# Layer 1 of a graph network: node-tile steps spread over other edge groups, sigmoid taken from tanh, one addition moved

**Profile.** The page is one execution under the profiler, slowest core; times in us unless marked ns, Lnnn a source line. Parts: engine busy times, 40 slices in busy tenths (PEclk is TensorE's granted clock), DMA queues, the critical chain, the costliest instruction groups (busy, mean ns, idle before and its releaser), DMA issues.

```text
span 8326.8 us, 100500 instructions
## 1 busy us (share of the span) xinstructions
PE 5223.1 (63%) x26618; PEld 3269.6 (39%) x26618; DVE 4887.7 (59%) x10772; ACT 1084.3 (13%) x3101; POOL 5215.2 (63%) x5570
## 2 busy tenths in 40 slices
PE   6447430355554554668888888867767767566665
PEld 1001000233443343445445455445545555445454
DVE  8999980344544544665555555547777776444443
ACT  0000000000110110112222322211111111001010
POOL 1778776777777777665454544445555554677775
PEclk9999999866666666678787877757777777556555
DMA  5000001222222222242222222432222224333335
GB/s 195 4 4 2 4 4 29 64 60 57 62 63 57 62 62 57 55 62 70 58 65 61 65 61 63 56 54 50 52 49 50 51 50 45 82 95 92 95 94 63
DMA packets 522656, 483.22 MB, mean 58 GB/s; under 512 B 350752, under 2 KB 429918, under 8 KB 520670
## 3 DMA queue, kind: packets, MB, share of 16 engines
q0 software_dynamic: 225280, 329.68, 19.6%
q1 hardware_dynamic: 284310, 144.74, 7.1%
q10 hardware_dynamic: 13000, 8.00, 0.3%
HBM read 405.94 MB, written 76.11 MB: 58 GB/s over the span
## 4 chain that ended last, share of the span: by engine, by line
PE 27%; POOL 24%; issue 18%; DMA 14%; DVE 14%; DVEq 2%; ACT 1%; SPq 0%; ACTq 0%; POOLq 0%; another core or an unknown queue 0%
POOL common L612 9%; POOL slots_src L581 8%; POOL slots_dst L581 6%; DVE sums L1279 4%; DMA late<-slots_dst 4%; PE psum L912 4%; PE psum L911 4%; PE psum L1077 3%; DVE late L1349 3%; DMA late<-in_attrs 3%; PE psum L918 3%; DMA common<-table,late 3%; PE psum L1066 2%; DMA common<-table,common 2%; PE psum L948 2%
## 5 line engine op out<-in xcount | busy, mean ns | idle before, releaser
L918 PE MATMUL psum<-common 128*125 128x160 f32 (+1 forms) x5472 | 1471.7, 433 | 2202.1 <-DVE sums L1279 1909.1
L612 POOL DMA_INDIRECT common<-table,late x1824 | 1736.4, 952 | 1271.0 <-DVEq L1439 634.5
L612 POOL DMA_INDIRECT common<-table,common x1824 | 1775.4, 973 | 1068.3 <-issue 518.1
L918 PEld LDWEIGHTS psum<-common 128*125 128x125 f32 (+1 forms) x5472 | 1198.7, 268 | 2536.3 <-DVE sums L1279 2000.8
L1279 DVE TENSOR_TENSOR sums<-sums,psum 125x160 f32 (+2 forms) x3648 | 1161.4, 318 | 389.8 <-PE psum L918 110.6
L581 POOL DMA_INDIRECT slots_src<-late x784 | 880.1, 1123 | 275.1 <-issue 230.9
L581 POOL DMA_INDIRECT slots_dst<-late x784 | 759.2, 968 | 266.3 <-issue 215.0
L1296 DVE TENSOR_TENSOR common<-common,iota_row 128x100 f32<-128x100 f32 x456 | 119.3, 262 | 1155.0 <-DMA common<-table,common 1121.9
L883 PE MATMUL psum<-sums,upto_b 128*128 128x504 bf16 x392 | 235.5, 601 | 493.5 <-DVE sums L1204 493.5
L1445 DVE TENSOR_TENSOR late<-common,psum 128x256 f32<-128x256 f32 x228 | 96.1, 421 | 725.1 <-PE psum L1077 725.1
L1296 DVE TENSOR_TENSOR late<-late,iota_row 128x128 f32<-128x128 f32 (+1 forms) x456 | 126.3, 277 | 672.5 <-DMA common<-table,late 639.8
(11 more groups left out here) (221 smaller groups left out, 8067.9 us busy)
## 6 DMA issues: line engine op xcount, KB each, us to landing
late<-slots_dst SPq DMA_DIRECT2D x152, 420.0 KB, 3.4
slots_dst<-late SPq DMA_DIRECT2D x1, 32025.0 KB, 92.4
common<-table,common POOLq DMA_INDIRECT x1824
common<-table,late POOLq DMA_INDIRECT x1824
late<-in_attrs SPq DMA_DIRECT2D x49, 544.0 KB, 5.1
slots_src<-late POOLq DMA_INDIRECT x784
slots_dst<-late POOLq DMA_INDIRECT x784
common<-slots_src SPq DMA_DIRECT2D x152, 36.0 KB
```

Of the source, the lines that this page charges most:

```text
L612: pool.indirect_dma_start(out=rows_x[:, s, t, :], out_offset=None, in_=table[layer], in_offset=bass.IndirectOffsetOnAxis(ap=rec[:, third, ...
L918: last = mm(o[0:high, :], hot[:, s, t, 0:high], rows_x[:, s, t, :], start=opens, stop=True, skip_group_check=True)
```

**Timings so far.**

| what | value |
|---|---|
| time, median of 3 runs | 8357.26 us (8315.5 to 8406.54) |
| profiled execution | 8328.54 us, span 8326.8 us |
| busy in the span: PE, DVE, ACT, POOL | 5223.1, 4887.7, 1084.3, 5215.2 us |
| Silu of the groups (L795), first to last start | 3701.5 to 5430.5 us |
| its table loads; Sigmoid's (L818); the root's (L707) | 48, 25, 25 of 1.283 us |
| a turn at a clock near full | 62.52 us (4246.11 to 4308.63) |
| Silu to Silu, plain group, granted clock 1.00 | 5.74 us (4424.57 to 4430.31) |
| Silu to Silu, plain group, granted clock 0.50 | 8.84 us (4465.64 to 4474.48) |
| Silu to Silu over the mixing, granted clock 1.00 | 9.69 us (4430.31 to 4440.00) |

**Computes.**

```python
h = relu(layernorm(x))
x = x + L1(h, node_vec1, src, dst, edge_attr_4, edge_attr_64)
# L1
hid = silu(edge_scalars @ fc_w1 / sqrt(64))
w = hid @ fc_w2 / sqrt(64)                    # 224 weights an edge
mid = messages(w, h[src], edge_attr)          # products, for each edge
agg = segment_sum(mid, dst, num_segments=N) / 4
pre = (h @ sc) * a + (agg @ lin2) * a         # a = node_vec1, one number a node
out = concat(silu(pre[:, :64]), sigmoid(pre[:, 64:96]) * pre_v)
```

**Change tried.** In layer 1, sigmoid(y) becomes (tanh(y/2) + 1)/2: ScalarE takes tanh with half the node scale (a new array half_a), copies the vectors with the same half scale, and VectorE multiplies by gate + 1. The node tile's steps move: staging into group 1 ahead of that group's Silu, transposes to groups 1 and 2, copies to 2 and 3, mixing to 3, gates to 4, the clearing of the sums to 5, the new rows and their moments to the start of VectorE's group 5, the root into group 6 ahead of its Silu, the normalised rows behind that Silu, with the store ahead of the last two writes. VectorE's addition of a group's fourth tile moves ahead of the last four message products.

```diff
-                    def hidden(i, g, more):
+                    def hidden(i, g, more, between=None):
...
                             stage_wide(third % SLOTS, s, n)
+                        if between:
+                            between()
                         act.wait_ge(hid_ready, n + 1)
                         wait_for(act, w_ready, n)
                         activation(hid, bank(3, 0, 2 * P), ACT.Silu, scale=.125).then_inc(hid_copied, 1)
...
                         for g in range(TURN):
+                            def between():
+                                if cur and g == 1:
+                                    stage(i, tile, edges)
+                                if cur and g == 6:
+                                    norm_root(i, 1)
                             if edges:
-                                hidden(i, g, not (last and g == TURN - 1))
+                                hidden(i, g, not (last and g == TURN - 1), between)
...
-                            if g == 1:
-                                stage(i, tile, edges)
-                            if g == 3:
+                            if g == 2:
                                 spread_low(i)
-                            if g == 5:
+                            if g == 3:
                                 spread_high(i)
-                            if g == 7:
+                            if g == 4:
                                 o = bank(7, rows=NT)
                                 act.wait_ge(n_mixed, i + ranks)
                                 activation(gate[0:NT, 0:S], o[:, 0:S], ACT.Silu, scale=st_a[0:NT, 0:1])
-                                activation(gate[0:NT, S:96], o[:, S:96], ACT.Sigmoid, scale=st_a[0:NT, 0:1])
-                                activation(fin[0:NT, 96:192], o[:, 96:192], ACT.Copy, scale=st_a[0:NT, 0:1]).then_inc(n_gated, 1)
-                            if g == 8:
-                                norm(i, 1, tile)
+                                activation(gate[0:NT, S:96], o[:, S:96], ACT.Tanh, scale=st_a2[0:NT, 0:1])
+                                activation(fin[0:NT, 96:192], o[:, 96:192], ACT.Copy, scale=st_a2[0:NT, 0:1]).then_inc(n_gated, 1)
+                            if g == 5:
+                                empty(i)
+                            if g == 6:
+                                norm_rows(i, 1, tile)
...
+                def norm_root(i, lag):
+                    act.wait_ge(n_moments, i + (ranks + 1 - lag))
+                    activation(root[0:NT, :], inverse[0:NT, :], ACT.Sqrt).then_inc(n_ready, 1)
...
+                            if cur and g == 1:
+                                turn_low(i)
                             if cur and g == 2:
-                                turn_low(i)
-                            if cur and g == 4:
                                 turn_high(i)
-                            if cur and g == 6:
+                            if cur and g == 3:
                                 pe.wait_ge(mix_ready, layer + 1)
                                 mixing(i)
...
                         if at:
                             add(n - 2, at, 2)
+                            add(n - 2, at, 3)
                         weigh(pieces[:, :, 0:1, :], rv[:, :, 0:1, :], 160, 1)
                         weigh(pieces[:, :, 4:6, :], rv[:, :, 1:3, :], 160, 2)
                         weigh(pieces[:, :, 1:3, :], rv[:, :, 1:3, :], 192, 2)
                         weigh(pieces[:, :, 3:4, :], rv[:, :, 0:1, :], 192, 1).then_inc(msg_ready, 1)
-                        if at:
-                            add(n - 2, at, 3)
...
-                            if cur and g == 8:
+                            if cur and g == 5:
                                 dve.wait_ge(n_gated, i)
                                 vecs = three(fin[0:NT, 96:192])
-                                tt(vecs, vecs, repeat(gate[0:NT, S:96].rearrange("p (o n) -> p o n", o=1), 1, 3), ALU.mult
-                                   ).then_inc(n_scaled, 1)
+                                stt(vecs, repeat(gate[0:NT, S:96].rearrange("p (o n) -> p o n", o=1), 1, 3), 1.0, vecs, ALU.add, ALU.mult
+                                    ).then_inc(n_scaled, 1)
...
+                                new_stats(i + ranks)
...
-                            if cur and g == 8:
-                                new_stats(i + ranks)
```

More of the change, by code:

```diff
@@ L79, in program @@
         scale_a = sb("scale_a", NTILES)
+        half_a = sb("half_a", NTILES)
         w_ss = sb("w_ss", S * V)
@@ L191, in program @@
         st_a = area.take(1)
+        st_a2 = area.take(1)
         g_lo = area.take(PER * P)
@@ L653, in _ @@
             scale_outer(0)
+            act.wait_ge(loaded, 64)
+            nc.scalar.mul(half_a[0:NT, :], scale_a[0:NT, :], .5)
             act.wait_ge(centred, 1)
@@ L682, in stage @@
                         copy(st_a[0:NT, :], scale_a[0:NT, bass.ds(tile, 1)])
+                        copy(st_a2[0:NT, :], half_a[0:NT, bass.ds(tile, 1)])
                     copy(st_x[0:NT, :], x[0:NT, bass.ds(tile * F, F)]).then_inc(n_staged, 1)
@@ L694, in spread_low, with empty @@
                     copy(h_t[0:V, NT:2 * NT], bank(7, 3 * P, 3 * P + NT, V)).then_inc(n_low, 1)
+                def empty(i):
                     copy(sums[:, bass.ds((i - 1) * (PER * F), PER * F)], repeat(zeros[:, 0:1], 1, PER * F)).then_inc(n_emptied, 1)
@@ L702, in spread_high, with norm_rows @@
                          ).then_inc(n_high, 1)
-                def norm(i, lag, tile):
+                def norm_root(i, lag):
                     act.wait_ge(n_moments, i + (ranks + 1 - lag))
                     activation(root[0:NT, :], inverse[0:NT, :], ACT.Sqrt).then_inc(n_ready, 1)
+                def norm_rows(i, lag, tile):
                     act.wait_ge(n_ready, i * 3 + (3 * (ranks - lag) + 1))
                     activation(bias[0:NT, :], less_mean[0:NT, :], ACT.Copy, scale=root[0:NT, 0:1]).then_inc(n_ready, 1)
-                    copy(x[0:NT, bass.ds(tile * F, F)], x_new[0:NT, :])
+                    if layer != 0:
+                        act.wait_ge(table_written, i * 16 + (TABLES[layer] - 16 * lag))
+                    act.wait_ge(n_ready, i * 3 + (3 * (ranks - lag) + 2))
+                    activation(h_new[0:NT, :], x_new[0:NT, :], ACT.Relu, bias=bias[0:NT, 0:1], scale=root[0:NT, 0:1]).then_inc(n_ready, 1)
                     if layer == 0:
@@ L713, in norm @@
                     else:
-                        act.wait_ge(table_written, i * 16 + (TABLES[layer] - 16 * lag))
-                    act.wait_ge(n_ready, i * 3 + (3 * (ranks - lag) + 2))
-                    activation(h_new[0:NT, :], x_new[0:NT, :], ACT.Relu, bias=bias[0:NT, 0:1], scale=root[0:NT, 0:1]).then_inc(n_ready, 1)
+                        act.wait_ge(n_ready, i * 3 + (3 * (ranks - lag) + 3))
+                        act.dma_start(rows_of(table[layer + 1], tile), h_new[0:NT, :]).then_inc(table_written, 16)
+                    copy(x[0:NT, bass.ds(tile * F, F)], x_new[0:NT, :])
                     activation(h[0:NT, bass.ds(tile * F, F)], x_new[0:NT, :], ACT.Relu, bias=bias[0:NT, 0:1],
                                scale=root[0:NT, 0:1]).then_inc(n_rows, 1)
-                    if layer != 0:
-                        act.wait_ge(n_ready, i * 3 + (3 * (ranks - lag) + 3))
-                        act.dma_start(rows_of(table[layer + 1], tile), h_new[0:NT, :]).then_inc(table_written, 16)
                 wait_for(act, n_rows, ranks)
@@ L744, in turn @@
                             spread_low(i)
+                            empty(i)
                             spread_high(i)
                         if prev:
-                            norm(i, 2, old)
+                            norm_root(i, 2)
+                            norm_rows(i, 2, old)
                         if cur:
@@ L803, in turn @@
                         for g in range(TURN):
+                            def between():
[3 more added lines that the diff above has]
+                                    norm_root(i, 1)
                             if edges:
-                                hidden(i, g, not (last and g == TURN - 1))
+                                hidden(i, g, not (last and g == TURN - 1), between)
+                            else:
+                                between()
                             if not cur:
                                 continue
-                            if g == 1:
-                                stage(i, tile, edges)
+                            if g == 2:
+                                spread_low(i)
                             if g == 3:
-                                spread_low(i)
-                            if g == 5:
                                 spread_high(i)
-                            if g == 7:
+                            if g == 4:
                                 o = bank(7, rows=NT)
```

**Effect.** Faster: a run takes 4.3% less time than it did.

The changed kernel takes 8013.23 us (median of 4 runs, 7991.15 to 8079.89) against 8377.69 us of the kernel before (4 runs, 8315.5 to 8406.54): a ratio of 0.957, 95% interval 0.953 to 0.962. In the two profiles the span goes from 8326.8 to 7989.4 us, that is by 337.4 us.

What follows compares the result with a forecast made beforehand. Layer 1's loop was taken as a ring of engines carried mostly by TensorE. 4.91 - 0.5 + 1.3 + 1.8 = 7.5 us a turn, times 24 turns, gave 180 us saved: 8178 us, range 8105 to 8285.

Steps and rivals of the forecast that it cites:

- The wait at the turn's start: Layer 1, turn's start: TensorE's 4.91 us idle behind ScalarE's wait for moments should vanish, less about 0.5 us.
- The clock behind the gap: Layer 1, behind TensorE's gap: one group slow at half clock, 1.22 us per matmul pair for 0.70; 1.8 us a turn.
- The moved addition: Layer 1, plain groups: earlier fourth addition frees 0.26 us in about eight groups, only at full clock; 1.3 us a turn.
- Sigmoid from tanh: Layer 1, ScalarE: sigmoid's table loads go, but the Silu after them waited for TensorE anyway; gain nothing.
- The root's and Silu's table loads in group 6: Layer 1, ScalarE's gap of group 6: loads barely fit; with VectorE's loop start they cost about 0.5 us.
- The strongest way to the other side: Layer 1: denser TensorE gets half clock, 76 more groups slow, 236 us against 180, 8413 us; slower 0.03.

**Why the prediction was wrong.**

The direction was right, the size was half: 180 us forecast, 364 measured, and 8013.23 us lies under the range of 8105 to 8285. (The 8357.3 us known ahead less 180 is 8177, for the 8178 that was put down.) Layer 1's edge loop goes in turns of nine groups of edges, each of which also finishes one tile of nodes. Of the 331.7 us that the loop lost in the profiles, about 141 came from the schedule itself and about 190 from the granted clock of TensorE. The clock's falls had cost the kernel before about 148 us behind the idle gap at each turn's start and about 68 us in the mixing (the ten matmuls that finish the node tile); the changed kernel has some 26 us of falls left. The forecast sized the schedule well and the clock badly.

**The wait at the turn's start.** TensorE idled there for 4.91 us, since ScalarE first had to wait for the moments of the new rows and to normalise them. The forecast took these 4.91 us a turn off the path, less 0.5. Measured: with the gap's idle time filled by products of no use, so that the clock behind it stayed full, a turn of the kernel before took 60.5 us; the changed kernel's takes 54.6. So the schedule alone, gap and moved addition together, is worth 5.9 us a turn, or 141 us in 24; the forecast's terms for the two came to 4.91 - 0.5 + 1.3 = 5.7. With moments, root and normalised rows put back behind the last group, and all else as in the changed kernel, the time was 8284.2 us: 271 of the 364 us gained were lost again. That is the main cause: one wait of ScalarE for the moments of the new rows, with the next turn's copy queued behind it, cost its own length and the clock behind it.

**The clock behind the gap: the step that failed.** The forecast said that the gap "leaves one group slow behind it", and counted 1.8 us a turn. In fact the clock falls to 0.50 (1.2 GHz) in the gap and in 17 of the 23 turns that begin with it stays there over one to three following groups: in one turn 8.63, 8.83 and 7.76 us where full clock gives 5.73, and that turn takes 69.0 us. In the other six the first group behind the gap alone is slowed, to 7.0 or 7.1 us; if nothing else disturbs it such a turn takes 62.5, and with the gap filled 60.5. All told these falls cost about 148 us, where the forecast counted 24 x 1.8 = 43. The changed kernel's Silus ran at a mean clock of 0.98 against 0.79. The turns of 68.5 us in the mean against the 62.5 of the turn that was read closely, both noted ahead of the forecast, already held 6 us a turn of falls of both kinds; the sum was built from the turn near full clock and put little of the difference down to the gap. The Trainium skill's TensorE: Matmul & The Clock Gate (Part 1: The HAM clock gate) puts it so: "the default state is throttled, and activity releases the throttle." At the gap the runs agree: 4.29 us of identity products in it, whose result nothing uses, made the kernel before faster, 8212.6 us against 8360.0 for the unfilled one beside it. The falls in the mixing, told next, came while TensorE was busy, and there the measurement decides.

**The clock in the mixing.** The forecast had no term for it. Before, in 12 of 24 turns the clock fell while TensorE was busy with the ten mixing products, and the mixing interval, the next group and the gap took 11.3, 8.8 and 13.0 us for 9.7, 5.6 and 11.4, some 6 us a turn and about 68 us in all. In the changed kernel no fall begins there. What starts these falls stays open: they came in 13 turns when only the addition was put back (8104.7 us, 91 more than the changed kernel, of which 34 are longer groups at full clock), and in 17 when the gap of the kernel before was filled. Neither the length of a gap nor the amount of work sorts these runs.

**The moved addition.** The forecast gave it 0.26 us a plain group: with VectorE's last addition late, a group's second scatter started 0.58 us behind the hidden product, and it was to start 0.32 us behind it. It measured 0.13: 5.73 to 5.60 us at full clock. The 0.32 us was a distance to the start of a weight load, the 0.58 one to the start of a matmul. Matmul to matmul, the distance is 0.58 with the addition late and 0.53 with it early, and the scatter's first pair then takes 0.30 us instead of 0.38, which makes up the 0.13. That the total of 1.3 us a turn came near the 1.4 that the late addition cost in the changed kernel is luck: some 0.6 us of it is the groups' 0.13, the other 0.8 comes from a second use of the addition that the forecast missed: the staging ahead of group 1's Silu waits for it, and with the addition late that group takes 7.07 us instead of 6.11.

**Sigmoid from tanh.** Forecast as nothing, and so it was: with sigmoid back the kernel took 8006.6 us, against 8013.2. Tanh follows the gate's Silu with no table load between (the starts are 0.19 us apart), where sigmoid had 25 loads of 1.283 us; ScalarE idles longer than that at that place. The Trainium skill's ScalarE: Activation LUTs (Table sets: the hidden batching unit) says to batch by set; the trace agrees that it saves loads (98 in layer 1's edge loop before, 50 in the changed kernel), and here the saved ones had cost no time.

**The root's and Silu's table loads in group 6.** The square root now stands in ScalarE's idle time ahead of that group's Silu, and the two loads of 1.28 us were forecast to fit barely. They nearly do: the Silu of group 6 comes 6.06 us behind group 5's, and the next interval is 5.33, so the turn loses about 0.2 us to them.

**The strongest way to the other side** was a denser TensorE granted half clock more often (8413 us). The opposite came: the clock of the edge loop rose from 0.79 to 0.98 with TensorE's work packed into 1397 us instead of 1729.

**What to carry to other kernels.**

Price an idle gap of TensorE by the gap and by the groups behind it at half clock: compare the mean period of a loop with that of its fastest turn, and look at the granted clock of short stretches of it before the difference is given to anything else. A long chain across engines (sums, moments, root, rows) is best cut into steps with whole groups of other work between, since moving its parts by one place only shortens the wait: with the moments taken ahead of the last group's messages and the root pulled just ahead of the same group's Silu, TensorE still waited 2.1 us, the clock still fell, and the kernel took 8193.7 us. When two starts are subtracted, check that both are of the same kind of instruction.

**What the runs showed that was not expected.**

- 36 matmuls of the identity with itself, 4.29 us a turn, put into TensorE's gap and used by nothing, took the kernel before from 8360.0 to 8212.6 us (ratio 0.981, 0.973 to 0.989).
- The granted clock also falls during dense work. In the kernel with the addition late, TensorE was busy 7.05 to 7.49 us of each 8 ahead of a fall, at clock 1.00, and all of the 8 us of the fall, at 0.64. Between two kernels that differ in one addition's place, falls that begin in the mixing came in none and in 13 of 24 turns.
- With the gap of the kernel before filled, the falls behind it cost 6 us in place of 148, but those in the mixing 106 in place of 68 (one profile of each).
- With the moments and the root pulled into the last group of the kernel before, a weight product ran at half clock behind a wait of 2.08 us, 1.78 us instead of 1.03. The changed kernel's two late falls stand behind waits of 2.72 and 3.30 us, while its waits of 0.95 us in every plain group brought no fall.
